# Transformer block on one core: the rest group's v by three small DMAs instead of a gather and a product

## The chip, the cores and the metric

The kernel runs on one core of one Trainium2 chip. The metric is the device time of one execution in microseconds (us). Engines: PE is TensorE (PEld its weight loads), DVE VectorE, ACT ScalarE, POOL GpSimd, SP SyncE, which here only issues DMAs. L803 is line 803 of the kernel.

## The reference

One block of a vision transformer, in fp32: patches of 16 images become 36 tokens each, two class tokens are put in front (38 tokens per image), then causal attention with one head of 128, then a layer of eight experts of which every token gets a weighted sum.

```python
h = tok(x)                                   # 16 images x 38 tokens x 256
xn = layernorm(h)
Q, K, V = xn @ Wq.T + bq, xn @ Wk.T + bk, xn @ Wv.T + bv
attn = softmax(causal(Q @ K.T) * 128 ** -0.5)
h = h + (attn @ V) @ Wo.T + bo
x = layernorm(h)
w = softmax(x @ gate_w + gate_b); w = w * (w >= 0.1); w = w / sum(w)
out = h + sum over e of w[:, e] * (x @ expert_w[e] + expert_b[e])
```

## The kernel before

**Tiles.** 16 images of 38 tokens don't fill tiles of 128 rows evenly. There are five tiles of three images each (`OWN` = 114 rows). The sixteenth image is cut into three pieces (`EXTRA` = 14 rows each, 42 rows in all, four of them empty) that fill rows 114 to 127 of tiles 2, 3 and 4 (`SHARED`). Everything that works row by row treats tiles 2 to 4 as 128 rows. Attention needs the image as a whole, so it has six groups: groups 0 to 4 are the 114 own rows of a tile, group 5 (`REST`) is the 42 rows of the sixteenth image.

**What group 5 needs.** Its q is copied together by ACT (`rest_q`, L489), its k is read in place with a stride. Its v must have its 42 rows on 42 partitions from 0 on. Before the change, ACT gathers the 42 columns of the transposed, normalised input into `xn1_rest` (`rest_x`, L485), PE multiplies them by Wv (`v.5`, L803, two fp32 matmuls, which the trace shows as four), and ACT copies the product out of its bank (`copy_v.5`, L494). The products `v.2` to `v.4` take only the 114 own rows of their tiles.

**Stages.** Per tile: embedding products, layernorm, transpose (`turn1`), q and k, v, scores, `max` on DVE, `exp` on ACT, transpose of the probabilities (`turnp`, L821) and ACT's copy of it (`copy_p`, L504), `pv` (L827) and ACT's copy (`copy_o`), `project` (L832), add and second layernorm (`norm2` on ACT, L515), transpose (`turn2`, L839), its high part copied by ACT (`x2_hi`, L521) and its low part by DVE (`x2_lo`, L550), then the gate and the expert products (`gated`, `expert`: three matmuls each, L700 to L702) and their weighted sum on DVE (`add_y`, L680). The gate's chain runs over ACT, DVE and POOL (`weights`) and ends in `w_stack`, which PE transposes (`turnw`, L845).

**Order.** Nothing is scheduled automatically. The table `ORDER` lists each engine's steps and `BANK_USE` lists who uses each of the eight PSUM banks one after the other; each user of a bank waits until its predecessor's result has been read. Engines run their list strictly in order and wait on semaphores. SP issues the loads, then waits for each tile's last `add_y` and stores it.

Of the kernel before, what the change touches and what calls it, by code (L numbers as in the profile page):

```python
# [10 lines left out]
P = 128  # L11
# [4 lines left out]
DC = D // P  # L16
F = CHANNELS * PATCH * PATCH
FC = F // P
HEAD = 128
# [9 lines left out]
TILES = 5  # L29
OWN = 3 * SEQ  # L30
EXTRA = P - OWN
SHARED = range(2, TILES)
# [4 lines left out]
REST = TILES  # L37
# [32 lines left out]
def _columns(*widths):  # L70
    at, n = {}, 0
    for name, width in widths:
# [38 lines left out]
    "vector": (  # L111
# [16 lines left out]


BANK_USE = (  # L130
# [8 lines left out]
)  # L139


# [24 lines left out]
def build(nc, w_and_x, x_t, rows_in, turn_in, wqkv_in, late_in, onehot_in, eb_in, expert_w, out):  # L166
    ctx = ExitStack()
    with ctx:
        def sb(name, shape, dt=F32):
            return ctx.enter_context(nc.sbuf_tensor(name, shape, dt))  # L170

        def sem(name):
            return ctx.enter_context(nc.semaphore(name))
# [37 lines left out]
        xn1_lo = sb("xn1_lo", [P, DC, TILES, P], F32R)  # L211
        wqk_hi = sb("wqk_hi", [P, DC, 2, HEAD], F32R)
        wqk_lo = sb("wqk_lo", [P, DC, 2, HEAD], F32R)
        xn1_rest = sb("xn1_rest", [P, DC, REST_SLOTS])
        q_rest = sb("q_rest", [P, REST_SLOTS])
        q_t = sb("q_t", [P, TILES, P])
        k_t = sb("k_t", [P, TILES, P])
# [78 lines left out]
        minus_rstd_ready, scaled_ready = sem("minus_rstd_ready"), sem("scaled_ready")  # L296
        xn1_ready, xn2_ready = sem("xn1_ready"), sem("xn2_ready")
        xn1_turned, xn1_t_ready = sem("xn1_turned"), sem("xn1_t_ready")
        xn1_rest_ready, q_rest_ready = sem("xn1_rest_ready"), sem("q_rest_ready")
        wqk_hi_ready, wqk_lo_ready = sem("wqk_hi_ready"), sem("wqk_lo_ready")  # L300
        xn1_hi_ready, xn1_lo_ready, gaps_cleared = sem("xn1_hi_ready"), sem("xn1_lo_ready"), sem("gaps_cleared")
        qk_done, qk_ready, v_done, v_ready = sem("qk_done"), sem("qk_ready"), sem("v_done"), sem("v_ready")
# [43 lines left out]
        def loads(engine, stage, i):  # L346
            if stage == "load_wl":
                c, chunks = WL_CUTS[i]
                engine.dma_start(wl_raw[:, c:c + chunks, :], w_and_x[:, c:c + chunks, :]).then_inc(wl_in[i], 16)
            elif stage == "load_x":  # L350
                at, n = FC * (START[i] - START[RAW_TILES]), FC * SLOTS_OF[i]
                engine.dma_start(x_raw[:, at:at + n], x_t[:, at:at + n]).then_inc(x_in[i], 16)
            elif stage == "load_ew":
                cols = slice(EW_START[i], EW_START[i] + DC * WIDTH[i])
                engine.dma_start(ew_raw[:, cols], expert_w[:, cols]).then_inc(ew_in[i], 16)
            elif stage == "load_rows":
                engine.dma_start(rows[0:TABLE_ROWS, :], rows_in).then_inc(rows_loaded, 16)
            elif stage == "load_turn":
                engine.dma_start(turn[:], turn_in).then_inc(turn_loaded, 16)
            elif stage == "load_wqkv":  # L360
                engine.dma_start(wqkv_raw[:], wqkv_in).then_inc(wqkv_loaded, 16)
            elif stage == "load_late":
                engine.dma_start(late[:], late_in).then_inc(late_loaded, 16)
            elif stage == "load_onehot":
                engine.dma_start(onehot_raw[0:TABLE_ROWS, :], onehot_in).then_inc(onehot_loaded, 16)
            elif stage == "load_eb":
                engine.dma_start(eb_raw[0:EB_ROWS, :], eb_in).then_inc(eb_loaded, 16)

        @block.sync
        def _(sp):  # L370
            for stage, i in steps_of("sync"):
                loads(sp, stage, i)
            for t in range(TILES):
                sp.wait_ge(y_added[t], EXPERTS)
                n = SLOTS_OF[t]
                sp.dma_start(out[START[t]:START[t] + n, :], acc[0:n, 0, t, :]).then_inc(out_stored, 16)
            sp.wait_ge(out_stored, 16 * TILES)
# [61 lines left out]
        def _(act):  # L439
            for stage, i in steps_of("scalar"):  # L440
# [33 lines left out]
                elif stage == "copy_qk":  # L474
# [3 lines left out]
                    for m, to in enumerate((q_t, k_t)):  # L478
# [1 line left out]
                        n = P if len(tiles) > 1 else SLOTS_OF[t]  # L480
                        nc.scalar.activation(to[:, t:t + len(tiles), 0:n], src[:, :, 0:n], ACT.Identity,
                                             bias=biases[:, m:m + 1]).then_inc(qk_ready, 1)
                elif stage == "rest_x":
                    act.wait_ge(xn1_t_ready, TILES)
                    nc.scalar.copy(xn1_rest[:].rearrange("p c (t n) -> p c t n", n=EXTRA),  # L485
                                   xn1_t[:, :, SHARED[0]:TILES, OWN:P]).then_inc(xn1_rest_ready, 1)
                elif stage == "rest_q":
                    act.wait_ge(qk_ready, 2 * len(QK_GROUPS))
                    nc.scalar.copy(q_rest[:].rearrange("p (t n) -> p t n", n=EXTRA),  # L489
                                   of_group(q_t, REST)).then_inc(q_rest_ready, 1)  # L490
                elif stage == "copy_v":
                    n = GROUP_SLOTS[i]
                    act.wait_ge(v_done, i + 1)
                    nc.scalar.copy(v[0:n, i, :], bank_of("v", i)[0:n, 0:HEAD]).then_inc(v_ready, 1)  # L494
                elif stage == "exp":
# [189 lines left out]
        def _(pe):  # L685
# [26 lines left out]
            for stage, i in steps_of("tensor"):  # L712
# [79 lines left out]
                                            c == 0, c == DC - 1)  # L792
                    ins.then_inc(qk_done, 1)
                elif stage == "v":
                    n = GROUP_SLOTS[i]
                    if i == REST:
                        pe.wait_ge(xn1_rest_ready, 1)
                    else:
                        pe.wait_ge(xn1_t_ready, i + 1)
                    b = take_bank("v", i)  # L800
                    for c in range(DC):
                        stat = xn1_rest[:, c, :] if i == REST else xn1_t[:, c, i, 0:n]
                        ins = nc.tensor.matmul(b[0:n, 0:HEAD], stat, wqkv[:, c, 2, :],  # L803
                                               start=c == 0, stop=c == DC - 1)
                    ins.then_inc(v_done, 1)
                elif stage == "scores":
# [16 lines left out]
                elif stage == "pv":  # L823
                    n = GROUP_SLOTS[i]
                    pe.wait_ge(probs_t_ready, i + 1)
                    pe.wait_ge(v_ready, i + 1)
                    nc.tensor.matmul(take_bank("pv", i)[:, 0:n], v[0:n, i, :], probs_t[0:n, i, 0:n], start=True,  # L827
                                     stop=True).then_inc(pv_done, 1)
                elif stage == "project":
# [122 lines left out]
```

## Time and profile before

| what | value |
|---|---|
| time before, median of 3 runs | 66.55 us (66.54 to 66.62) |
| the profiled execution's own time | 66.86 us |
| its span in the trace | 65.1 us |
| PE busy | 61.2 us (94%) |
| DVE, ACT, POOL busy | 49.8, 33.7, 27.7 us |
| granted TensorE clock | full in every slice |
| DMA traffic between 22 us and 56 us | nearly none |

The span runs from the first to the last recorded instruction; 1.76 us of the profiled time lie outside it. Starts are in us from the span's start, durations in us. A PE row's duration includes the time in which its results still drain, so rows overlap: what one matmul costs the queue is the distance from its start to the next start.

### The profile page before, as it was taken

How to read it: one execution, taken by the hardware profiler on the slowest of the kernel's cores; microseconds unless marked ns; L12 is line 12 of the kernel's file. 1: busy time of each engine (PE TensorE's matmuls, PEld its weight loads, DVE VectorE, ACT ScalarE, POOL GpSimd, SP SyncE). 2: the span in 40 equal slices, each digit the busy share in tenths (PEclk: the TensorE clock that was granted, in tenths of full speed). 3: DMA queues.
4: the chain of work that ended last, by engine and by line, in shares of the span. 5: the costliest groups of instructions: out<-in, count | busy, mean ns of one | idle time of the engine just before them, and what ended most of it. 6: DMA issues, size and time to landing. Idle time of an engine off the chain costs nothing.

```text
span 65.1 us, 1334 instructions
## 1 busy us (share of the span) xinstructions
PE 61.2 (94%) x389; PEld 52.5 (81%) x389; DVE 49.8 (77%) x156; ACT 33.7 (52%) x114; POOL 27.7 (43%) x73
## 2 busy tenths in 40 slices
PE   5989999999998999999999999999999999999930
PEld 3648799999997999986778887898798887998920
DVE  0016799999679989999363888997969979989850
ACT  0613779388959498897677564595125031200000
POOL 4000033868029868805840477367483592000000
PEclk9999999999999999999999999999999999999999
DMA  0899999999800000000000000000000000024022
GB/s 0 157 421 403 334 402 397 349 379 419 349 33 0 0 0 0 5 5 0 10 0 0 0 0 0 0 0 5 0 0 0 10 0 0 0 71 147 11 81 81
DMA packets 3157, 6.62 MB, mean 102 GB/s; under 512 B 338, under 2 KB 1614, under 8 KB 3150
## 3 DMA queue, kind: packets, MB, share of 16 engines
q1 hardware_dynamic: 2718, 5.72, 24.8%
q10 hardware_dynamic: 432, 0.82, 3.5%
q8 instruction: 3, 0.05, 0.3%
q14 instruction: 4, 0.03, 0.2%
HBM read 5.91 MB, written 0.63 MB: 100 GB/s over the span
## 4 chain that ended last, share of the span: by engine, by line
PE 89%; DMA 6%; DVE 1%; issue 1%
PE bank L700 16%; PE bank L702 16%; PE bank L701 16%; DMA wl_raw<-w_and_x 6%; PE bank L721 5%; PE bank L803 4%; PE bank L746 4%; PE bank L744 3%; PE bank L832 3%; PE bank L747 3%; PE bank L827 2%; PE bank L839 2%; PE bank L813 2%; PE bank L769 2%; PE bank L787 2%; PE bank L821 1%
## 5 line engine op out<-in xcount | busy, mean ns | idle before, releaser
L700 PE MATMUL bank<-ew_hi,xn_hi 128*128 128x512 f32 (+5 forms) x52 | 19.2, 370 | 0.0
L702 PE MATMUL bank<-ew_hi,xn_lo 128*128 128x512 f32 (+5 forms) x52 | 17.8, 342 | 0.0
L701 PE MATMUL bank<-ew_lo,xn_hi 128*128 128x512 f32 (+5 forms) x52 | 17.8, 342 | 0.0
L680 DVE SCALAR_TENSOR_TENSOR acc<-bank,scaled,acc 128x256 f32<-128x256 f32 (+1 forms) x35 | 15.6, 477 | 1.5 <-ACT acc L540 0.7
L702 PEld LDWEIGHTS bank<-ew_hi,xn_lo 128*128 128x128 f32 (+1 forms) x52 | 9.5, 183 | 1.4
L700 PEld LDWEIGHTS bank<-ew_hi,xn_hi 128*128 128x128 f32 (+1 forms) x52 | 9.7, 186 | 1.1
L701 PEld LDWEIGHTS bank<-ew_lo,xn_hi 128*128 128x128 f32 (+1 forms) x52 | 9.6, 184 | 0.8
L412 POOL TENSOR_TENSOR rstd<-var_eps,minus_half 128x1 f32<-128x1 f32 (+1 forms) x10 | 6.2, 623 | 0.8
L410 POOL TENSOR_SCALAR var_eps<-moments 128x1 f32<-128x1 f32 (+1 forms) x10 | 3.2, 320 | 6.8 <-DVE moments L556 6.5
L446 ACT CAST ew_hi<-ew_raw 128x512 fp32r<-128x512 f32 (+2 forms) x10 | 5.3, 541 | 0.3 <-DMA ew_raw<-expert_w 0.3
L405 POOL TENSOR_TENSOR ew_lo<-ew_raw,ew_hi 128x256 fp32r<-128x256 f32 (+1 forms) x6 | 4.9, 831 | 0.0
L422 POOL TENSOR_SCALAR gate_cols<-gate_cols 128x1 f32<-128x1 f32 (+1 forms) x5 | 1.2, 237 | 8.4 <-DVE picked L648 8.4
L746 PE MATMUL bank<-wl_lo,x_hi 128*128 128x256 f32 x18 | 4.8, 296 | 0.0
L747 PE MATMUL bank<-wl_hi,x_lo 128*128 128x256 f32 x18 | 4.5, 281 | 0.0
L550 DVE TENSOR_TENSOR ew_lo<-ew_raw,ew_hi 128x256 fp32r<-128x256 f32 x10 | 4.4, 471 | 0.0
L544 ACT CAST w_stack_t<-bank 72x128 fp32r<-72x128 f32 (+1 forms) x5 | 1.3, 257 | 5.8 <-PE bank L845 5.8
L714 PE MATMUL bank<-const-bfloat16-1.0 128*128 128x256 bf16 x16 | 3.6, 414 | 0.8 <-PEq L941 0.8
L721 PE MATMUL bank<-wl_raw 128*114 128x256 f32 x12 | 3.7, 431 | 0.3 <-DMA wl_raw<-w_and_x 0.3
L405 POOL TENSOR_TENSOR x_lo<-wl_raw,x_hi 128x228 fp32r<-128x228 f32 x1 | 0.6, 635 | 7.6 <-ACT x_hi L446 7.6
L562 DVE CAST wl_hi<-wl_raw 128x256 fp32r<-128x256 f32 x1 | 0.3, 295 | 4.6 <-DMA wl_raw<-w_and_x 4.6
L446 ACT CAST x_hi<-x_raw 128x384 fp32r<-128x384 f32 x6 | 2.9, 510 | 1.5 <-DMA x_raw<-x_t 1.4
L714 PEld LDWEIGHTS bank<-const-bfloat16-1.0 128*128 128x128 bf16 x16 | 2.2, 142 | 1.7 <-issue 0.7
(115 smaller groups left out, 151.0 us busy)
## 6 DMA issues: line engine op xcount, KB each, us to landing
ew_raw<-expert_w SPq DMA_DIRECT2D x3, 512.0 KB, 10.4
x_raw<-x_t SPq DMA_DIRECT2D x3, 384.0 KB, 7.9
wl_raw<-w_and_x ACTq DMA_DIRECT2D x1, 488.0 KB, 6.4
wl_raw<-w_and_x SPq DMA_DIRECT2D x1, 488.0 KB, 5.7
wqkv_raw<-wqkv_in SPq DMA_DIRECT2D x1, 384.0 KB, 7.6
out<-acc SPq DMA_DIRECT2D x3, 128.0 KB
late<-late_in SPq DMA_DIRECT2D x1, 317.0 KB, 8.2
ew_raw<-expert_w SPq DMA_DIRECT2D x1, 264.0 KB, 8.9
```

The costliest lines, as they stand in the source:

```text
L405: nc.gpsimd.tensor_tensor(of(lo, i), of(raw, i), of(hi, i).bitcast(F32), ALU.subtract).then_inc(part_ready[(stage, "gpsimd")], 1)
L412: nc.gpsimd.tensor_tensor(rstd[0:n, which, i, :], var_eps[0:n, which, i, :], minus_half[0:n, :], ALU.pow).then_inc(rstd_ready[which], 1)
L446: nc.scalar.copy(of(hi, i), of(raw, i)).then_inc(part_ready[(stage, "scalar")], 1)
L550: return nc.vector.tensor_tensor(out_ap, raw, hi.bitcast(F32), ALU.subtract)
L680: nc.vector.scalar_tensor_tensor(out=acc[0:n, chain, t, :], in0=bank_of("y", y)[0:n, at:at + D], scalar=scaled[0:n, t, e:e + 1], in1=befor ...
L700: nc.tensor.matmul(out_ap, stat_hi, mov_hi, start=start, stop=False)
L701: nc.tensor.matmul(out_ap, stat_hi, mov_lo, start=False, stop=False)
L702: return nc.tensor.matmul(out_ap, stat_lo, mov_hi, start=False, stop=stop)
L714: nc.tensor.matmul(bank_of("warm_up", 0)[:, 0:D], one[:, 0:P], one, start=True, stop=True)
L721: nc.tensor.matmul(b[0:OWN, 0:D], wl_raw[:, c, D:D + OWN], wl_raw[:, c, 0:D], start=c == 0, stop=False)
L746: nc.tensor.matmul(b[0:n, 0:D], xh[:, c, :], wl_lo[:, c, :], start=False, stop=False)
L747: nc.tensor.matmul(b[0:n, 0:D], xl[:, c, :], wl_hi[:, c, :], start=False, stop=False)
```

## The change

The gather `rest_x`, the product `v.5`, the copy `copy_v.5` and the buffer `xn1_rest` go. `v.2` to `v.4` and their copies now take all 128 rows of their tiles (`SLOTS_OF` in place of `GROUP_SLOTS`). After its loads SP waits for each of these copies and issues a DMA that moves rows 114 to 127 of that tile's v (14 rows of 512 bytes) to their place in the rest group's v. `pv.5` waits for the three DMAs. The rows of `ORDER` lose the three steps and keep everything else in its place; the banks are dealt anew.

```diff
 "tensor":
-        "project.1 scores.5 turnp.2 expert.3 turnp.3 expert.4 pv.2 v.5 turn2.1 turnp.4 pv.3 expert.5 turnp.5 "
+        "project.1 scores.5 turnp.2 expert.3 turnp.3 expert.4 pv.2 turn2.1 turnp.4 pv.3 expert.5 turnp.5 pv.4 "
...
 BANK_USE = (
-    "embed.0 v.1 qk.2 scores.3 turnp.2 pv.2 turnp.5 pv.5 project.3 y.3 turnw.2 bias.2 y.17 bias.4 y.9",
-    "embed.1 project.0 scores.2 turnp.1 pv.1 scores.4 turnp.3 turn2.1 y.5 bias.1 y.16 turnw.4",
-    "embed.2 turn1.4 v.4 turnp.4 pv.4 project.2 bias.0 y.7 y.20 y.22",
+    "embed.0 v.1 qk.2 scores.3 turnp.2 pv.2 pv.4 project.2 bias.0 y.7 y.20 y.22",
+    "embed.1 project.0 scores.2 turnp.1 pv.1 scores.4 turnp.3 turnp.4 y.5 bias.1 y.16 turnw.4",
+    "embed.2 turn1.4 v.4 turnp.5 turnw.0 project.4 turnw.1 y.10 turnw.3",
...
-        xn1_rest = sb("xn1_rest", [P, DC, REST_SLOTS])
...
         def _(sp):
             for stage, i in steps_of("sync"):
                 loads(sp, stage, i)
+
+            for t in SHARED:
+                sp.wait_ge(v_ready, t + 1)
+                rows_to = slice(EXTRA * (t - SHARED[0]), EXTRA * (t - SHARED[0] + 1))
+                sp.dma_start(v[rows_to, REST, :], v[OWN:P, t, :]).then_inc(v_rest_in, 16)
             for t in range(TILES):
                 sp.wait_ge(y_added[t], EXPERTS)
...
-                elif stage == "rest_x":
-                    act.wait_ge(xn1_t_ready, TILES)
-                    nc.scalar.copy(xn1_rest[:].rearrange("p c (t n) -> p c t n", n=EXTRA),
-                                   xn1_t[:, :, SHARED[0]:TILES, OWN:P]).then_inc(xn1_rest_ready, 1)
...
                 elif stage == "copy_v":
-                    n = GROUP_SLOTS[i]
+                    n = SLOTS_OF[i]
...
                 elif stage == "v":
-                    n = GROUP_SLOTS[i]
-                    if i == REST:
-                        pe.wait_ge(xn1_rest_ready, 1)
-                    else:
-                        pe.wait_ge(xn1_t_ready, i + 1)
+                    n = SLOTS_OF[i]
+                    pe.wait_ge(xn1_t_ready, i + 1)
...
                 elif stage == "pv":
                     n = GROUP_SLOTS[i]
                     pe.wait_ge(probs_t_ready, i + 1)
-                    pe.wait_ge(v_ready, i + 1)
+                    if i == REST:
+                        pe.wait_ge(v_rest_in, 16 * len(SHARED))
+                    else:
+                        pe.wait_ge(v_ready, i + 1)
```

PE's queue around the removed product, before: `pv.2`, `v.5` (two rows), `turn2.1` (two rows), `turnp.4`, `pv.3`.

```order
L827 MATMUL bank0<-probs_t,v 128x114 [waits probs_t_ready,v_ready]
L803 MATMUL bank6<-wqkv_raw,xn1_rest 42x128 [waits scores_ready,xn1_rest_ready]
L803 MATMUL bank6<-wqkv_raw,xn1_rest 42x128
L839 MATMUL bank1<-turn,xn2 128x114 [waits probs_t_ready,xn2_ready]
L839 MATMUL bank1<-turn,xn2 128x114
L821 MATMUL bank2<-turn,probs 114x114 [waits v_ready,probs_ready]
L827 MATMUL bank5<-probs_t,v 128x114 [waits v_ready,probs_t_ready]
```

The same place after the change.

```order
L826 MATMUL bank0<-probs_t,v 128x114 [waits probs_t_ready,v_ready]
L838 MATMUL bank6<-turn,xn2 128x114 [waits scores_ready,xn2_ready]
L838 MATMUL bank6<-turn,xn2 128x114
L817 MATMUL bank1<-turn,probs 114x114 [waits probs_t_ready,probs_ready]
L826 MATMUL bank7<-probs_t,v 128x114 [waits v_ready,probs_t_ready]
```

The two rows of `v.5` are gone; `turn2.1` follows `pv.2` directly and goes to bank 6 instead of bank 1, so that besides `norm2.1` it waits for the reader of `scores.5` and no longer for `copy_p.3`.

PE's queue around `pv.5`, before: `turnp.5`, `pv.4`, the gate product `gated.2`, `pv.5`, `turnw.0`.

```order
L821 MATMUL bank0<-turn,probs 42x42 [waits o_t_ready,rest_ready]
L827 MATMUL bank2<-probs_t,v 128x114 [waits probs_t_ready,v_ready]
L700 MATMUL bank1<-ew_hi,xn2_hi 114x264 [waits xn2_lo_ready]
L701 MATMUL bank1<-ew_lo,xn2_hi 114x264
L702 MATMUL bank1<-ew_hi,xn2_lo 114x264
L700 MATMUL bank1<-ew_hi,xn2_hi 114x264 [waits xn2_lo_ready]
L701 MATMUL bank1<-ew_lo,xn2_hi 114x264
L702 MATMUL bank1<-ew_hi,xn2_lo 114x264
L827 MATMUL bank0<-probs_t,v 128x42 [waits probs_t_ready,v_ready]
L845 MATMUL bank4<-turn,w_stack 72x114 [waits y_added0,w_stack_ready]
```

The same place after the change.

```order
L817 MATMUL bank2<-turn,probs 42x42 [waits v_ready,rest_ready]
L826 MATMUL bank0<-probs_t,v 128x114 [waits o_t_ready,v_ready,probs_t_ready]
L700 MATMUL bank1<-ew_hi,xn2_hi 114x264 [waits xn2_lo_ready,probs_t_ready]
L701 MATMUL bank1<-ew_lo,xn2_hi 114x264
L702 MATMUL bank1<-ew_hi,xn2_lo 114x264
L700 MATMUL bank1<-ew_hi,xn2_hi 114x264 [waits xn2_lo_ready]
L701 MATMUL bank1<-ew_lo,xn2_hi 114x264
L702 MATMUL bank1<-ew_hi,xn2_lo 114x264
L826 MATMUL bank4<-probs_t,v 128x42 [waits y_added0,v_rest_in,probs_t_ready]
L844 MATMUL bank2<-turn,w_stack 72x114 [waits probs_t_ready,w_stack_ready]
```

The order is the same. `pv.5` now waits for the DMAs (`v_rest_in`) and, with bank 4, for the reader of the product that used the bank before (`y_added0`); `pv.4`, now in bank 0, waits for the copy of `pv.2` too.

ACT's queue there, before: `exp.3` and `exp.4`, the gather, `copy_p.2`, `copy_p.3`, `norm2.1`, `copy_v.4`, `exp.5`, `x2_hi.1`.

```order
L498 ACTIVATE probs,row_sum<-scores,minus_max 114x114 [waits scores_ready] x2
L485 COPY xn1_rest<-xn1_t 128x84 [waits xn1_t_ready]
L504 COPY probs_t<-bank0 114x114 [waits probs_turned]
L504 COPY probs_t<-bank1 114x114 [waits probs_turned]
L515 ACTIVATE xn2<-h2,moments 114x256 [waits var2_ready]
L494 COPY v<-bank2 114x128 [waits v_done]
L498 ACTIVATE probs,row_sum<-scores,minus_max 42x42 [waits scores_ready]
L521 CAST xn2_hi<-bank1 128x2x114 [waits xn2_turned]
```

After the change.

```order
L498 ACTIVATE probs,row_sum<-scores,minus_max 114x114 [waits scores_ready] x2
L504 COPY probs_t<-bank0 114x114 [waits probs_turned]
L504 COPY probs_t<-bank1 114x114 [waits probs_turned]
L515 ACTIVATE xn2<-h2,moments 114x256 [waits var2_ready]
L494 COPY v<-bank2 128x128 [waits v_done]
L498 ACTIVATE probs,row_sum<-scores,minus_max 42x42 [waits scores_ready]
L521 CAST xn2_hi<-bank6 128x2x114 [waits xn2_turned]
```

The gather is gone, the copy of v takes 128 rows, and nothing else changes place. DVE's and POOL's queues are the same in both kernels.

## Rows read from the trace of the kernel before

**Rows 1.** The page, engines, clock and chain

```profile
PE 61.2 (94%) x389; PEld 52.5 (81%) x389; DVE 49.8 (77%) x156; ACT 33.7 (52%) x114; POOL 27.7 (43%) x73
...
PEclk9999999999999999999999999999999999999999
...
PE 89%; DMA 6%; DVE 1%; issue 1%
```

**Rows 2.** Timeline of PE: start us, us, engine, line, op, out<-in

```profile
31.54 0.27 PE L827 MATMUL bank<-probs_t,v 114*128 114x114 f32 x1
31.74 0.63 PE L803 MATMUL bank<-wqkv_raw,xn_rest 128*42 128x128 f32 x4
...
32.10 0.27 PE L803 MATMUL bank<-wqkv_raw,xn_rest 128*42 128x128 f32 x1
32.30 0.41 PE L839 MATMUL bank<-turn,xn 114*128 114x114 f32 x2
32.55 0.26 PE L821 MATMUL bank<-turn,probs 114*114 114x114 f32 x1
...
34.95 0.41 PE L827 MATMUL bank<-probs_t,v 42*128 42x42 f32 x2
```

**Rows 3.** Timeline of PE, first products of v and transposes

```profile
22.69 0.38 PE L769 MATMUL bank<-turn,xn 128*128 128x128 f32 x2
22.91 0.60 PE L803 MATMUL bank<-wqkv_raw,xn_t 128*114 128x128 f32 x4
23.34 0.38 PE L769 MATMUL bank<-turn,xn 128*128 128x128 f32 x2
```

**Rows 4.** Timeline of ACT

```profile
30.14 0.25 ACT L485 COPY xn_rest<-xn_t 128x84 f32<-128x84 f32 x1
...
30.94 0.26 ACT L504 COPY probs_t<-bank 114x114 f32<-114x114 f32 x1 [0.40 <-PE bank L821]
31.09 0.51 ACT L515 ACTIVATE xn<-h,moments 114x256 f32<-114x256 f32 x1
31.50 0.26 ACT L494 COPY v<-bank 114x128 f32<-114x128 f32 x1
31.65 0.33 ACT L498 ACTIVATE probs<-scores,minus_max 42x42 f32<-42x42 f32 x1
...
32.75 0.35 ACT L521 CAST xn_hi<-bank 128x228 fp32r<-128x228 f32 x1 [0.68 <-PE bank L839]
...
35.06 0.27 ACT L526 ACTIVATE raw_logits<-bank,minus_rstd 114x8 f32<-114x8 f32 x1 [0.28 <-PE bank L702]
```

**Rows 5.** Timeline at 19.8 us, all engines

```profile
19.82 0.72 DVE L550 TENSOR_TENSOR xn_lo<-xn_t,xn_hi 128x228 fp32r<-128x228 f32 x2
...
20.72 0.19 PEld L700 LDWEIGHTS bank<-xn_hi,wqk_hi 128*128 128x128 f32 x1 [0.33 <-issue]
```

**Rows 6.** Timeline of DVE

```profile
32.30 0.24 DVE L620 TENSOR_SCALAR probs<-probs,row_inv 42x42 f32<-42x42 f32 x1
33.14 0.40 DVE L550 TENSOR_TENSOR xn_lo<-bank,xn_hi 128x228 fp32r<-128x228 f32 x1 [0.61 <-ACT xn_hi L521]
33.45 0.48 DVE L680 SCALAR_TENSOR_TENSOR acc<-bank,scaled,h 114x256 f32<-114x256 f32 x1
```

**Rows 7.** Timeline of POOL

```profile
33.15 0.23 POOL L416 TENSOR_SCALAR minus_rstd<-rstd 114x1 f32<-114x1 f32 x1
```

**Rows 8.** Timeline at the end

```profile
62.48 0.48 DVE L680 SCALAR_TENSOR_TENSOR acc<-bank,scaled,acc 128x256 f32<-128x256 f32 x1 [0.22 <-PE bank L702]
62.99 0.33 SPq L376 DMA_DIRECT2D out<-acc  x1
```

**Rows 9.** Waits: engine line <- releaser: us in total, times, longest

```profile
SPq L168 <- DMA out<-acc: 1.4, 1, 1.4
```

**Rows 10.** DMA issues: size, us to landing

```profile
wl_raw<-w_and_x SPq DMA_DIRECT2D x1, 244.0 KB, 3.8
turn<-turn_in ACTq DMA_DIRECT2D x1, 65.5 KB, 7.2
```

More of the change, by code:

```diff
@@ L298, in build @@
         xn1_turned, xn1_t_ready = sem("xn1_turned"), sem("xn1_t_ready")
-        xn1_rest_ready, q_rest_ready = sem("xn1_rest_ready"), sem("q_rest_ready")
+        v_rest_in, q_rest_ready = sem("v_rest_in"), sem("q_rest_ready")
         wqk_hi_ready, wqk_lo_ready = sem("wqk_hi_ready"), sem("wqk_lo_ready")
@@ L794, in _ @@
                 elif stage == "v":
-                    n = GROUP_SLOTS[i]
-                    if i == REST:
-                        pe.wait_ge(xn1_rest_ready, 1)
-                    else:
-                        pe.wait_ge(xn1_t_ready, i + 1)
+                    n = SLOTS_OF[i]
+                    pe.wait_ge(xn1_t_ready, i + 1)
                     b = take_bank("v", i)
                     for c in range(DC):
-                        stat = xn1_rest[:, c, :] if i == REST else xn1_t[:, c, i, 0:n]
-                        ins = nc.tensor.matmul(b[0:n, 0:HEAD], stat, wqkv[:, c, 2, :],
+                        ins = nc.tensor.matmul(b[0:n, 0:HEAD], xn1_t[:, c, i, 0:n], wqkv[:, c, 2, :],
                                                start=c == 0, stop=c == DC - 1)
```

20 rows, old and new, of tables (BANK_USE, ORDER) are left out of this document.

## The prediction

> **What bounds the kernel now.** I read the page first. PE is busy for 61.2 of 65.1 us, its clock is full in every slice, and the chain that ended last is PE for 89% of the span [rows 1]. The reader should see that PE is not merely busy: it is the chain. The next question is whether PE ever waits for anybody between 31 and 36 us, where the change sits. The timeline of PE there shows rows that follow each other without a gap worth the name [rows 2]; the table of waits has no wait of PE's matmuls there for another engine. So every piece of PE's queue that goes is worth its whole length, as long as what comes after it is ready earlier too. Then I read the timelines of ACT, DVE and POOL around the place, to see how much earlier "ready" is [rows 4, 6, 7], and last the end of the trace, where the only DMAs of this phase give a price for a transfer [rows 8 to 10].
>
> **What is removed.** `v.5` shows four matmuls of 128 columns. The last one of `pv.2` starts at 31.54, `v.5` at 31.74, its fourth at 32.10, `turn2.1` at 32.30 [rows 2]. Passes of this width elsewhere are 0.11 apart: the transposes go from 22.69 to 22.91 for two, the product `v.1` from 22.91 to 23.34 for four [rows 3]. So `v.5` costs 0.56 us from its start to its successor's, of which 0.36 are between its own passes and 0.20 after the last; and 0.20 stand ahead of it where 0.11 are usual. If `turn2.1` could follow `pv.2` at the usual distance it would start at 31.54 + 0.11 = 31.65, and PE would gain 32.30 - 31.65 = 0.65 us.
>
> Three things decide how much of it comes. The first is whether the 0.20 ahead of `v.5` shrinks. Both edges of the 42-column product show 0.20 in place of 0.11 [rows 2], so it belongs to `v.5` by that reading; if it does not, `turn2.1` starts at 31.74 and the gain is 0.56. The Trainium skill says the same of the cause ("TensorEngine Tiling (Array Packing)", Key Properties: a change of tiling mode drains the engine); whether a 42-column product counts as such a change no row here shows. By that rule the gain is 0.65, without it 0.56.
>
> The second is `norm2.1`, which `turn2.1` needs. It ends at 31.09 + 0.51 = 31.60 [rows 4]. It can't come earlier although the gather ahead of it (0.25 us at 30.14) goes: `copy_p.3` in between waits for PE's `turnp.3` until 30.94, as its bracket says [rows 4], and `turnp.3` stands ahead of the change. From the end of a row to PE's start there is a delay that no wait here shows for ACT. The lower bound is 0.03, which SP took after DVE (62.96 to 62.99) [rows 8]. The upper bound is the one place where PE's weight load followed another engine closely: DVE ends at 19.82 + 0.72 = 20.54, PE loads at 20.72, 0.18 later [rows 5]. So `turn2.1` may start at 31.63 to 31.78. Taken with the 31.65 and 31.74 above, it starts between 31.65 and 31.78, and the gain is 0.52 to 0.65. I take 31.70, near the middle, since neither end has a row of the same pair of engines: **a gain of 0.60 us**.
>
> The third is what comes after it. `turnp.4`, `pv.3`, `expert.5` need things that were ready before 31.5. `turnp.5` needs DVE's scaled probabilities, done at 32.30 + 0.24 = 32.54 and not tied to PE [rows 6]; in the new kernel it stands at about 33.07, half a us later. ACT's `x2_hi.1` waited 0.68 for PE [rows 4]; it moves by the 0.60, to 32.15, and ACT is then free, since `exp.5` started at 31.65 and its two rows are over by about 32.1. DVE's `x2_lo.1` waited 0.61 for ACT [rows 6]: it can move by 0.60 and no more. It and `add_y.0` behind it (33.45 + 0.48 = 33.93 before, about 33.33 then) move with the rest [rows 6]. POOL's `minus_rstd` for tile 1 is fixed, at 33.15 + 0.23 = 33.38 [rows 7]; ACT's `scale_l.1`, which needs it, comes from 35.06 down to 34.46 [rows 4], so a whole us remains. Everything later on these engines waits for these or for PE, and moves with them. No load is left to anchor it.
>
> **What is added.** First, `v.2` to `v.4` load 128 columns where they loaded 114. These are 12 passes on PE's path. The upper bound: if a pass grew with its columns, 0.108 x 14/114 = 0.013 each, 0.16 us together. The nearest row is the pair of transposes with 128 columns loaded and 128 moved: 0.11 apart, the same as `v.1` with 114 loaded [rows 3]. So it costs nothing; 0.16 stays for the range. ACT's copies of v go from 114 to 128 partitions with equally many elements on each; the row is 0.26 us [rows 4] and I leave it so.
>
> Second, the three DMAs. SP has nothing else in its queue until the first store at 56 us, so its waits delay nobody. The first two can be issued by 30 us. The third waits for `copy_v.4`, which ends at 31.50 + 0.26 = 31.76 [rows 4], and is issued at 31.79. Nothing in the trace moves 7 KB from SBUF to SBUF. The nearest transfer is the last store, 128 KB: issued at 62.99, 0.33 to issue [rows 8], then SP waited 1.4 for it [rows 9], 1.73 together. The lower bound is that less its data; the upper one is the 244 KB load at the start with 3.8 us, in a full queue [rows 10]. (The 7.2 us of the 65.5 KB load stand behind megabytes of other loads [rows 10]; here the queue is empty.) I take 1.73, since the queue is as empty as it was at the store: landed at 33.52, seen by PE by 33.70 at the latest. `pv.5` stood at 34.95 [rows 2] and then stands at 34.35. There is 0.65 us of cover, so the DMAs cost nothing.
>
> A rule of the Trainium skill speaks against so small a transfer ("DMA: Bandwidth & Descriptors", the table of cost components): about 2.0 us are fixed however few the bytes. The store's 1.73 us is close to it. By the rule the data would be seen at 31.79 + 2.0 + 0.18 = 33.97, still ahead of 34.35, so the sum stays.
>
> Third, `pv.5` now also waits, through bank 4, for `add_y.0`, done at about 33.33 against 34.35. `pv.4` waits through bank 0 for `copy_o.2`, which ACT does ahead of the `copy_p.4` that `pv.4` needs anyway. `gated.2` waits for the same copy. Before, `turn2.1` waited for `copy_p.3`, done at 31.20; now it waits for the reader of `scores.5`, a wait that `v.5` had before and did not stand on. The swap of the other two banks changes no wait that ended last. All of these cost nothing, and would cost at most what their cover lacks.
>
> **The sum.** -0.60 for `v.5`, 0 for the wider v, 0 for the DMAs, 0 for the banks. The profiled execution would take 66.86 - 0.60 = 66.26. It stands 0.31 above the median of 66.55, which lies outside what changes, so the median becomes **65.95 us**.
>
> **The rivals.** (A) The DMA lands late and `pv.5` takes the place of `v.5` as the stall: the side on which the kernel gets slower. `pv.5` stands in PE's queue ahead of `turnw.0` and 25 us of expert products, and the projects of tiles 2 to 4 need its result; all would wait. Above 2.38 us from issue to landing (34.17, seen at 34.35) it begins to cost, above 2.98 us it costs more than the gain. With the 3.8 us of the first load: 34.17 against 31.79 + 3.8 = 35.59, 1.42 lost, net +0.82, 67.4 us. Against it: the queue is idle and the store took 1.73. (B) A landing between 2.4 and 2.9, or a copy on ACT that no longer comes in time for PE, gives back 0.1 to 0.5: about 66.25. For it speaks that several covers are only tenths of a us. (C) The gain is capped at the end: DVE's last add waited only 0.22 us for PE [rows 8]. If DVE's backlog of adds did not move along, PE's 0.60 would be worth 0.22 and the time 66.3. Against it: DVE waited 0.61 just after the place [rows 6], and its later waits are on ACT and PE, so its whole queue moves. (D) Nothing comes of it because `norm2.1` or something like it is late by the full 0.5: 66.55. The row of `norm2.1` speaks against it.
>
> **How the numbers follow.** Forecast 0.69; B and C together 0.15; D 0.06; A 0.10. What can be told from no change is 0.2%, 0.13 us. Of B and C all but 0.01 still count as faster. D and a little of A and B is no change: so faster 0.83, same 0.08, slower 0.09. The forecast's own range is 65.85 to 66.1. The range reaches down to 65.8, since 0.65 may come and ACT is a little freer, and up to 66.45, which takes in B, C and the 0.16 of the wider v, and leaves D and A out.
>
> **What would show it.** In the new profile `turn2.1` starts at 31.65 to 31.78 behind `pv.2`; `turnp.5` near 33.07, `pv.5` near 34.35 without a gap ahead of it; ACT's `x2_hi.1` near 32.15; PE's passes of `v.2` to `v.4` still 0.11 apart; the last matmul 0.6 earlier. A gap ahead of `pv.5` would be A or B; an add at the end that no longer waits for PE would be C; a `turn2.1` at 32.0 or later would mean that I misjudged its wait.

## The result, and the profile after

| | before | after |
|---|---|---|
| median of 21 runs each, us | 66.64 (66.54 to 67.5) | 66.16 (65.86 to 67.34) |
| mean of the same runs, us | 66.72 | 66.39 |
| ratio, 95% interval | | 0.9909 (0.9897 to 0.9921) |
| profiled execution, its span, us | 66.86, 65.1 | 66.07, 64.3 |

By the ratio the kernel is 0.9% faster, 0.61 us. The ratio leaves out disturbed runs, after the change six of the 21, at 66.9 to 67.3 us, and the section on the experiments shows in profiles a delay of that size. The forecast of 65.95 us was a gain of 0.60. By the medians of all runs the gain is 0.48 us, by the means 0.33.

The timeline of PE after the change, at the place of [rows 2] (start us, us, engine, line, op):

```profile
31.25 0.37 PE L826 MATMUL bank<-probs_t,v 114*128 114x114 f32 x2
31.48 0.41 PE L838 MATMUL bank<-turn,xn 114*128 114x114 f32 x2
31.73 0.26 PE L817 MATMUL bank<-turn,probs 114*114 114x114 f32 x1
...
34.13 0.41 PE L826 MATMUL bank<-probs_t,v 42*128 42x42 f32 x2
```

And `pv.2` from its first pass in the profile before:

```profile
31.44 0.37 PE L827 MATMUL bank<-probs_t,v 114*128 114x114 f32 x2
```

`turn2.1` starts 0.23 us behind the first pass of `pv.2`; before it was 0.86 (31.44 to the 32.30 of [rows 2]). That is 0.63 us, and `pv.5` keeps it: 34.13 - 31.25 = 2.88 against 34.95 - 31.44 = 3.51. The rest of the 0.8 us between the two spans lies ahead of the place, where `pv.2` is 0.19 earlier.

ACT after the change, for [rows 4]:

```profile
30.91 0.51 ACT L515 ACTIVATE xn<-h,moments 114x256 f32<-114x256 f32 x1
31.32 0.26 ACT L494 COPY v<-bank 128x128 f32<-128x128 f32 x1
31.47 0.33 ACT L498 ACTIVATE probs<-scores,minus_max 42x42 f32<-42x42 f32 x1
...
31.93 0.35 ACT L521 CAST xn_hi<-bank 128x228 fp32r<-128x228 f32 x1
```

`norm2.1` ends at 31.42 and `turn2.1` starts at 31.48: it followed within 0.06 us. ACT's wait of 0.68 ahead of `x2_hi.1` is gone, and so is DVE's 0.61 [rows 6]: the first row below has no bracket. DVE's last add, the second row, still waits 0.22 us for PE, as in [rows 8]: the whole queue moved.

```profile
32.31 0.40 DVE L550 TENSOR_TENSOR xn_lo<-bank,xn_hi 128x228 fp32r<-128x228 f32 x1
...
61.69 0.48 DVE L680 SCALAR_TENSOR_TENSOR acc<-bank,scaled,acc 128x256 f32<-128x256 f32 x1 [0.22 <-PE bank L702]
```

SP after the change: its three new DMAs from first issue to the end of the last, and the last alone.

```profile
28.55 3.81 SPq L376 DMA_DIRECT2D v<-v  x3
31.61 0.75 SPq L376 DMA_DIRECT2D v<-v  x1
```

A stretch of the same trace (from and to, length, granted clock, DMA share, GB/s): the data of the last one moves between 33.0 and 33.2 us, from 1.4 us behind the start of its issue on.

```profile
33.00:33.20 0.20, 1.00 0.17 36
```

### The profile page after: what moved, and what is told of

It reads as the page before. It is cut to its first block, busy times and chain, and to the rows that moved or that the text cites. A ratio compares the mean times of both kernels' runs of the same rounds, so it can differ in the third digit from the quotient of the medians.

```text
span 64.3 us, 1325 instructions
## 1 busy us (share of the span) xinstructions
PE 60.6 (94%) x385; PEld 52.3 (81%) x385; DVE 49.7 (77%) x156; ACT 33.3 (52%) x112; POOL 27.4 (43%) x73
## 4 chain that ended last, share of the span: by engine, by line
PE 89%; DMA 6%; DVE 1%; issue 0%
PE bank L700 17%; PE bank L702 16%; PE bank L701 16%; PE bank L721 6%; DMA wl_raw<-w_and_x 6%; PE bank L799 3%; PE bank L746 3%; PE bank L744 3%; PE bank L831 3%; PE bank L747 3%; PE bank L826 3%; PE bank L809 2%; PE bank L838 2%; PE bank L769 2%; PE bank L787 1%; PE bank L817 1%
```

## The experiments

Ratios are to the kernel before, run on the same chip in the same job. The changed kernel's own ratio, 0.9909, comes from another job than those of the experiments.

**Without the DMAs** (`no_dma`).

```diff
-            for t in SHARED:
-                sp.wait_ge(v_ready, t + 1)
-                rows_to = slice(EXTRA * (t - SHARED[0]), EXTRA * (t - SHARED[0] + 1))
-                sp.dma_start(v[rows_to, REST, :], v[OWN:P, t, :]).then_inc(v_rest_in, 16)
+            nc.gpsimd.memset(v[:, REST, :], 1.0).then_inc(v_rest_in, 16)
...
-                        pe.wait_ge(v_rest_in, 16 * len(SHARED))
+                        pe.wait_ge(v_rest_in, 16)
```

> The changed kernel without its three DMAs; the rest group's v is filled with ones at the start, so the sixteenth image's attention is left out. Theory (the DMAs are covered): same time as the changed kernel, ratio to before 0.991, pv.5 at the same 2.88 us behind pv.2, last matmul at the same place. Rival (part of the gain is lost to the DMA's landing or to SP's work): faster than the changed kernel by what is lost, 0.1 to 0.3 us, ratio 0.987 to 0.989, and the distance from pv.2 to pv.5 shrinks by as much.

```profile
31.32 0.37 PE L823 MATMUL bank<-probs_t,v 114*128 114x114 f32 x2
...
34.18 0.41 PE L823 MATMUL bank<-probs_t,v 42*128 42x42 f32 x2
```

All six runs lie between 66.13 and 66.37 us. From `pv.2` to `pv.5` it is 34.18 - 31.32 = 2.86 us, against 2.88 with the DMAs. In an execution where they land in time they cost nothing. The ratio, 0.9931 (0.9915 to 0.9947), is even 0.15 us above the changed kernel's. No row accounts for that, and the two come from different jobs, so I don't read differences of this size from one job to another.

**Only the wider v** (`wide_v`): the kernel before with this edit in `v` and in `copy_v`.

```diff
-                    n = GROUP_SLOTS[i]
+                    n = REST_SLOTS if i == REST else SLOTS_OF[i]
```

> The kernel before, with only the products v.2 to v.4 and their copies on 128 rows instead of 114; the gather and v.5 stay. Theory (a pass costs by what it moves, not by what it loads): same time as before, ratio 1.000, passes 0.11 us apart. Rival (a pass grows with the loaded columns): 12 passes x 0.013 = 0.16 us slower, ratio 1.002.

Ratio 1.0006 (0.9991 to 1.0021), which can't tell the two apart. The profiles can. `v.3` and `v.4` in the kernel before, up to `turn2.0`:

```profile
24.40 1.04 PE L803 MATMUL bank<-wqkv_raw,xn_t 128*114 128x128 f32 x8
25.27 0.36 PE L839 MATMUL bank<-turn,xn 114*128 114x114 f32 x2
```

The same with 128 columns loaded:

```profile
24.45 1.07 PE L803 MATMUL bank<-wqkv_raw,xn_t 128*128 128x128 f32 x8
25.36 0.26 PE L839 MATMUL bank<-turn,xn 114*128 114x114 f32 x1
```

0.87 us against 0.91 for eight passes, so 0.005 each, 0.06 us for twelve. Neither my zero nor the 0.16 of the bound.

**The old banks** (`old_banks`): the changed kernel with the eight rows of `BANK_USE` from before, less `v.5`. One of them:

```diff
-    "embed.4 scores.5 turn2.1 y.6 y.8 y.13",
+    "embed.4 scores.5 y.6 y.8 y.13",
```

> The changed kernel with the PSUM banks dealt as before (v.5 struck from its row). Theory (the banks change no wait that ends last): same as the changed kernel, ratio to before 0.991, turn2.1 within 0.05 us of its distance of 0.23 us behind pv.2. Rival (the new deal also bought the 0.2 us by which the changed kernel was already ahead at pv.2 in the profiles): ratio 0.993 to 0.994 and pv.2 near 31.44 instead of 31.25.

Ratio 0.9957 (0.9929 to 0.9985), nine runs from 66.07 to 66.95 us, median 66.26. By the ratios, which come from two jobs, this is 0.3 us slower than the changed kernel. But `no_dma` ran in the same job as this one, with the new banks, and its median was 66.20: 0.06 us apart. The one run at 66.95, which stays in the ratio, is late by the size that the changed kernel's late runs have. The profile has `turn2.1` 0.23 us behind `pv.2` as in the changed kernel, `pv.5` 2.96 behind it instead of 2.88, at a mean granted clock of 0.995. Nothing there shows a loss of 0.3; whether the new deal is worth a tenth is not settled.

**v.5 made twice** (`v5_twice`).

```diff
-                    for c in range(DC):
+                    for turn_no in range(2 if i == REST else 1):
+                        for c in range(DC):
...
```

> The kernel before with the product v.5 made twice in its bank (the second overwrites the first, the result is the same). Theory (v.5's passes lie bare on PE's path): slower by four more passes at 0.12, 0.45 us, ratio 1.007. If the edges of 0.20 us came once per product, the second would cost 0.56 to 0.65 us, ratio 1.0085 to 1.010. Rival (some other engine would have been late anyway): less than 0.3 us, ratio below 1.0045.

```profile
31.71 1.07 PE L804 MATMUL bank<-wqkv_raw,xn_rest 128*42 128x128 f32 x8
32.71 0.42 PE L840 MATMUL bank<-turn,xn 114*128 114x114 f32 x2
```

From start to successor 1.00 us for eight passes against 0.56 for four: the second product costs 0.44, without new edges. The ratio, 1.009 (1.0074 to 1.0106), says 0.49 to 0.71 us, a little more than the place shows; no row shows where the rest arises. Nothing made up for any of it.

**v.5 on 128 columns** (`v5_wide`).

```diff
-        xn1_rest = sb("xn1_rest", [P, DC, REST_SLOTS])
+        xn1_rest = sb("xn1_rest", [P, DC, P])
...
+            nc.gpsimd.memset(xn1_rest[:], 0.0).then_inc(stack_cleared, 1)
...
-                        ins = nc.tensor.matmul(b[0:n, 0:HEAD], stat, wqkv[:, c, 2, :],
+                        ins = nc.tensor.matmul(b[0:P if i == REST else n, 0:HEAD], stat, wqkv[:, c, 2, :],
```

> The kernel before with the product v.5 on 128 stationary columns (the gathered buffer filled up with zeros) instead of 42; its rows 42 to 127 are not used. Theory (the 0.20 us at both edges come from the narrow stationary side): from the last pass of pv.2 to turn2.1 five steps of 0.11 to 0.12, 0.58 us instead of 0.76, and 0.15 to 0.2 us faster than before, ratio 0.997 to 0.998. Rival (the edges come from the switch between kinds of product or from the waits): 0.76 us as before, ratio 1.000.

```profile
31.36 0.37 PE L829 MATMUL bank<-probs_t,v 114*128 114x114 f32 x2
31.57 0.62 PE L805 MATMUL bank<-wqkv_raw,xn_rest 128*128 128x128 f32 x4
32.03 0.36 PE L841 MATMUL bank<-turn,xn 114*128 114x114 f32 x2
32.23 0.26 PE L823 MATMUL bank<-turn,probs 114*114 114x114 f32 x1
```

A product three times as wide is cheaper: from `pv.2` to `turn2.1` 0.67 us instead of 0.86, and `turn2.1` itself takes 0.20 instead of 0.25. Ratio 0.9976 (0.996 to 0.9992). The extra at the edges does belong to the 42-column product. The Trainium skill ("TensorEngine Tiling (Array Packing)", Key Properties) says that a change of tiling mode drains the engine. These rows agree with it if a 42-column product counts as such a change, which no run here shows.

**The dead buffer kept** (`kept_buffer`).

```diff
+        xn1_rest = sb("xn1_rest", [P, DC, REST_SLOTS])
```

> The changed kernel with the unused buffer xn1_rest still allocated, so that all later buffers lie where they lay before. In the three profiles without the buffer the load of x for tile 4 is used at 12.8 to 12.9 us and the second transposes stand at 16.5 to 16.6; in the three with it 13.1 to 13.3 and 16.7 to 16.8. Theory (that is chance of the arrival of loads): same as the changed kernel, ratio to before 0.991, marks anywhere between. Rival (the addresses matter): 0.1 to 0.2 us slower than the changed kernel, ratio 0.993 to 0.994, marks at 13.1 and 16.7.

Ratio 0.9906 (0.9884 to 0.9927), and `pv.2` starts at 31.16 us, no later than in the changed kernel: the buffer's place in memory is not what the profiles differ by ahead of the change. That it is how the loads arrive is my guess and not shown.

The same profile has something that matters more. Below are its `pv.2`, the weight load of `pv.5` and `pv.5`, then the DMA queues of two stretches, 31.5 to 31.9 us and 32.6 to 34.2 (queue, kind: packets, MB, share of 16 engines):

```profile
31.16 0.37 PE L827 MATMUL bank<-probs_t,v 114*128 114x114 f32 x2
...
34.16 0.29 PEld L827 LDWEIGHTS bank<-probs_t,v 42*128 42x128 f32 x2 [0.30 <-issue]
34.20 0.38 PE L827 MATMUL bank<-probs_t,v 42*128 42x42 f32 x2
...
q8 instruction: 1, 0.02, 20.7%
...
q1 hardware_dynamic: 28, 0.01, 2.6%
```

Ahead of `pv.5` the weight load idles for 0.15 us in the changed kernel's profile, here for 0.30, and `pv.5` stands 3.04 us behind `pv.2` instead of 2.88. The copy of the probabilities and `add_y.0`, which it also needs, were done by 33.2, so it waited for the third DMA. That had been issued at 31.50 and landed at about 34.16, 2.66 us later, although all of its packets had moved by 33.2. The section on the probe takes up the packet on `q8`.

**norm2.1 first** (`norm_first`).

```diff
-        "copy_p.3 norm2.1 copy_v.4 exp.5 x2_hi.1 copy_o.2 copy_p.4 copy_o.3 copy_p.5 ew_hi.6 copy_o.4 "
+        "norm2.1 copy_p.3 copy_v.4 exp.5 x2_hi.1 copy_o.2 copy_p.4 copy_o.3 copy_p.5 ew_hi.6 copy_o.4 "
```

> The changed kernel with ACT's norm2.1 ahead of copy_p.3 instead of behind it. In the changed kernel turn2.1 starts 0.13 us after the last pass of pv.2 where 0.10 is usual, and 0.06 after norm2.1's end. Theory (turn2.1 just misses norm2.1, and nothing else waits for it): norm2.1 starts at about 30.7 instead of 30.9, turn2.1 0.10 behind pv.2's last pass, 0.03 us faster, which is not measurable: ratio to before as the changed kernel, 0.991. Rival (the 0.13 is an edge of another kind): 0.13 stays. Second rival: copy_p.3, later by 0.3, holds up pv.3 or turnp.4, whose bank it frees: a gap there of 0.1 us or more, ratio 0.992 to 0.993.

```profile
30.72 0.51 ACT L515 ACTIVATE xn<-h,moments 114x256 f32<-114x256 f32 x1 [0.49 <-DVE moments L556]
```

```profile
31.26 0.37 PE L826 MATMUL bank<-probs_t,v 114*128 114x114 f32 x2
31.47 0.36 PE L838 MATMUL bank<-turn,xn 114*128 114x114 f32 x2
31.66 0.26 PE L817 MATMUL bank<-turn,probs 114*114 114x114 f32 x1
31.76 0.39 PE L826 MATMUL bank<-probs_t,v 114*128 114x114 f32 x2
...
34.96 0.39 PE L826 MATMUL bank<-probs_t,v 42*128 42x42 f32 x2 [0.84 <-issue]
```

From `pv.2` to `pv.3` it takes 0.50 instead of 0.58 us, which fits a `turn2.1` that had just missed `norm2.1` in the changed kernel; it is one profile of each. Ratio 0.9914 (0.9884 to 0.9944), too coarse for 0.08. What mattered more stands in the last row: here `pv.5` waits 0.84 us. The bracket's "issue" means that the profile names nothing that released it; `probe`, below, shows that it was a DMA.

**The rest group's small products filled up** (`pad_rest`).

```diff
-                    stat = q_rest[:] if i == REST else q_t[:, i, 0:n]
+                    stat = q_rest[:, 0:OWN] if i == REST else q_t[:, i, 0:n]
...
-                    nc.tensor.transpose(take_bank("turnp", i)[0:n, 0:n], probs[0:n, i, 0:n],
-                                        ident[0:n, 0:n]).then_inc(probs_turned, 1)
+                    nc.tensor.transpose(take_bank("turnp", i)[0:OWN, 0:OWN], probs[0:OWN, i, 0:OWN],
+                                        ident[0:OWN, 0:OWN]).then_inc(probs_turned, 1)
...
-                    nc.tensor.matmul(take_bank("pv", i)[:, 0:n], v[0:n, i, :], probs_t[0:n, i, 0:n], start=True,
+                    nc.tensor.matmul(take_bank("pv", i)[:, 0:n], v[0:OWN, i, :], probs_t[0:OWN, i, 0:n], start=True,
```

> The changed kernel with the rest group's three remaining small products filled up with zeros: scores.5 with 114 stationary columns, turnp.5 as 114x114, pv.5 over 114 rows; the results are the same. Theory (42-wide products cost 0.09 us extra at each edge): the extra before turnp.5 (0.33 instead of 0.23), before pv.5 (0.22 instead of 0.12) and behind it (0.24 instead of 0.11), before scores.5 (0.31 instead of 0.22) go, 0.3 to 0.4 us in all, less 0.03 for the wider transpose: ratio to before 0.985 to 0.987. Rival (the edges are not from the width): ratio 0.991, distances as they were. The four memsets that POOL gets at the start cost nothing in either.

```profile
34.80 0.39 PE L829 MATMUL bank<-probs_t,v 114*128 114x42 f32 x2 [0.99 <-issue]
```

The kernel fills the columns and rows up with zeros, set at the start by POOL. Three of seven runs lay at 65.4 to 65.5 us, four at 66.5 to 67.0; the ratio of 0.9814 (0.9779 to 0.9848) stands for the first. By the ratios these are 0.63 us below the changed kernel, more than the 0.3 to 0.4 that I had expected from the edges. In its profile `pv.5` waits 0.99 us.

**A probe for the landing** (`probe`).

```diff
...
+                elif stage == "probe":
+                    pool.wait_ge(v_rest_in, 16 * len(SHARED))
+                    nc.gpsimd.memset(landed[:], 0.0)
```

> The changed kernel with one more step on POOL, where it is idle: a memset of one column that waits for the three DMAs. Its start shows when they have landed. The two profiles in which pv.5 visibly waited (0.84 and 0.99 us) had it at 34.96 and 34.80, 3.3 to 3.4 us after the third DMA's issue; one with a wait of 0.17 had it at 34.20, 2.7 us after. Theory (a landing takes 2.6 to 2.7 us as a rule, so that it just makes pv.5 at 34.13): the memset at 34.1 to 34.2. Rival (1.73 us as I estimated, and only late in some executions): the memset at 33.4 to 33.5.

```profile
31.57 0.75 SPq L377 DMA_DIRECT2D v<-v  x1
...
34.84 0.10 POOL L425 MEMSET landed<- 128x1 f32 x1 [1.68 <-DMA v<-v]
...
34.88 0.39 PE L830 MATMUL bank<-probs_t,v 42*128 42x42 f32 x2 [0.71 <-issue]
```

This kernel ran once, in 66.75 us. Stretches of its trace (from and to, length, clock, DMA share, GB/s):

```profile
32.40:32.60 0.20, 1.00 0.37 82
...
32.80:33.00 0.20, 1.00 0.07 15
33.00:33.20 0.20, 1.00 0.10 18
...
33.60:33.80 0.20, 1.00 0.03 3
```

The third DMA was issued at 31.57 and landed at 34.84, 3.27 us later, and `pv.5` started 0.04 us behind that, after a wait of 0.71. The DMA queues of three stretches, 32.3 to 32.7 us, 32.7 to 33.4 and 33.4 to 34.5 (queue, kind: packets, MB, share of 16 engines), show what else moved:

```profile
q8 instruction: 1, 0.02, 18.5%
...
q1 hardware_dynamic: 26, 0.01, 4.7%
...
q1 hardware_dynamic: 2, 0.00, 0.6%
```

Between 32.4 and 32.6 us one packet of 16 KB starts on a queue of the kind "instruction": the chip fetches a block of the program. It takes 18.5% of 16 engines for 0.4 us, which is 1.18 us of one engine. Of the third DMA's 28 packets 26 move on time. Two move 0.6 to 0.8 us later, just when the fetch ends, and the DMA counts as landed 1.0 us after those. The profiles of `norm_first` and `pad_rest`, the other two with a long wait, show the same: the fetch starts between 32.4 and 32.6, 26 packets move before 33.4, two after it.

In the changed kernel's profile the fetch started between 30.4 and 30.6, all 28 packets move by 33.2, and the second DMA had the stragglers (2 packets at 31.4 to 31.8), with time to spare. In `kept_buffer` it started between 31.6 and 31.8 and took 20.7% of 16 engines for 0.4 us, 1.32 us: it ended among the third DMA's packets, which were hardly late, and yet that DMA landed 2.66 us after its issue, about 1.0 behind its last packets. So each late landing that a profile caught has the fetch running beside the DMA's packets. No experiment moves the fetch: that it is the cause is argued from these times, not shown. Over the fourteen kernels' profiles, one of each, the fetch starts anywhere from 30.4 to 33.4 us.

**The DMAs issued late** (`dmas_late`, with the probe).

```diff
-                sp.wait_ge(v_ready, t + 1)
+                sp.wait_ge(v_ready, TILES)
```

> The changed kernel with the same probe, and with all three DMAs issued only after the last copy of v, one behind the other (0.75 to 0.86 us to issue each). Theory (pv.5 waits, and every us of it is lost): third issue at about 33.1, landed 2.6 later at 35.7, pv.5 at 35.7 instead of 34.13, 1.6 us slower than the changed kernel, ratio to before 1.013 to 1.016. Rival (idle time or other engines make up for a part): pv.5 as late, but the end less than 1.2 us later, ratio below 1.009.

```profile
33.53 0.75 SPq L377 DMA_DIRECT2D v<-v  x1
...
35.49 0.10 POOL L425 MEMSET landed<- 128x1 f32 x1 [2.07 <-DMA v<-v]
```

```profile
31.48 0.37 PE L830 MATMUL bank<-probs_t,v 114*128 114x114 f32 x2
...
35.53 0.39 PE L830 MATMUL bank<-probs_t,v 42*128 42x42 f32 x2 [1.11 <-issue]
```

The last of SP's three issues began at 33.53; it landed at 35.49, 2.0 us later, 0.4 after its last data. In this profile the fetch had started between 30.6 and 30.8 and was over before any of the three DMAs. So a landing with no fetch beside it takes 2.0 us, by this one profile, and not the 2.6 that I had expected by now; so the end came 1.2 us late instead of 1.6. Ratio 1.0098 (1.0064 to 1.0131), 1.26 us above the changed kernel; `pv.5` stands 4.05 behind `pv.2` instead of 2.88, 1.17 more. Of a late landing nothing is made up. The 1.26 puts ratios of two jobs together; by the medians it is 1.12.

**The copy of v of tile 4 moved forward** (`early_copy`).

```diff
-        "copy_p.1 copy_qk.2 scale_l.0 copy_o.1 copy_v.2 rest_q.0 gate_exp.0 copy_v.3 exp.3 exp.4 copy_p.2 "
-        "copy_p.3 norm2.1 copy_v.4 exp.5 x2_hi.1 copy_o.2 copy_p.4 copy_o.3 copy_p.5 ew_hi.6 copy_o.4 "
+        "copy_p.1 copy_qk.2 scale_l.0 copy_o.1 copy_v.2 rest_q.0 gate_exp.0 copy_v.3 copy_v.4 exp.3 exp.4 copy_p.2 "
+        "copy_p.3 norm2.1 exp.5 x2_hi.1 copy_o.2 copy_p.4 copy_o.3 copy_p.5 ew_hi.6 copy_o.4 "
```

> The changed kernel with ACT's copy of v of tile 4 straight behind that of tile 3 (29.1 instead of 31.3), so that SP issues the third DMA right behind the second, at about 30.2. Theory (the runs of 66.9 to 67.3 us of the changed kernel and the waits of 0.2 to 1 us ahead of pv.5 are late landings): landed by 33.0, 33.9 when late, pv.5 never waits, all runs between 65.8 and 66.3 us, ratio of all to before 0.990 to 0.991. Rival (the late landings come from something that hits any DMA by several us, or the slow runs have another cause): runs of 67 us stay. What it could cost: exp.3 and exp.4 come 0.15 later, turnp.2 at 29.6 needs exp.2 only, so nothing.

```profile
28.40 2.45 SPq L376 DMA_DIRECT2D v<-v  x3
...
33.98 0.41 PE L826 MATMUL bank<-probs_t,v 42*128 42x42 f32 x2
```

All six runs lie between 65.79 and 66.16 us, ratio 0.9903 (0.9883 to 0.9922). SP's three issues now end at 28.40 + 2.45 = 30.85. The trace has two stragglers as well, at 32.0 to 32.3 us, and `pv.5` at 33.98 doesn't wait for them. Six runs alone prove little, since `kept_buffer` had no late one in six either. Together it is plainer: of the 49 runs of the five kernels that issue the third DMA at about 31.5 us (the changed one, `old_banks`, `kept_buffer`, `norm_first`, `pad_rest`) 13 took 0.9 to 1.7 us longer than the fastest of their kernel and the other 36 at most 0.5; all 18 of `no_dma`, `early_copy` and `pad_early` stay within 0.64.

**Both** (`pad_early`: the edits of `pad_rest` and `early_copy` together).

> The changed kernel with the rest group's small products filled up to 114 (as in pad_rest) and the copy of v of tile 4 moved forward (as in early_copy). The profile of pad_rest had pv.5 waiting 0.99 us for the DMAs, its runs fell to 65.4 and 67.0. Theory: pv.5 would be due at 33.65 there and no longer waits, from scores.5 to turnw.0 0.6 us less than in the changed kernel, all runs near 65.4, ratio to before 0.981 to 0.983. Rival: the wait ahead of pv.5 stays in part, since the landing (33.0 to 33.9) is now needed 0.5 earlier: ratio 0.984 to 0.990 with runs apart from each other.

```profile
31.03 0.38 PE L829 MATMUL bank<-probs_t,v 114*128 114x114 f32 x2
...
32.52 0.26 PE L820 MATMUL bank<-turn,probs 114*114 114x114 f32 x1
32.62 0.39 PE L829 MATMUL bank<-probs_t,v 114*128 114x114 f32 x2
...
33.56 0.31 PE L829 MATMUL bank<-probs_t,v 114*128 114x42 f32 x2
33.70 0.27 PE L847 MATMUL bank<-turn,w_stack 114*72 114x114 f32 x1
```

Ratio 0.9811 (0.9784 to 0.9839), six runs from 65.11 to 65.75 us, median 65.33: 1.3 us below the kernel before, and by the ratios 0.65 below the changed one. From `pv.2` to `turnw.0` 2.67 us instead of 3.22. It beats both kernels.

## Why the prediction was right, point by point

- **PE's queue is the chain, and what leaves it is worth its length.** Right: `v5_twice` loses the second product in full, `dmas_late` loses its wait in full.
- **v.5 costs 0.56 to 0.65 us, and I took 0.60.** The place gave 0.63, inside the bounds; that the 0.60 came so near the measured gain is partly luck, since this miss of 0.03 and the one of 0.06 at the wider v go opposite ways. The part that I left open, whether the 0.20 ahead of `v.5` was its own, was: `v5_wide` takes it away without taking `v.5` away.
- **norm2.1's end decides the start of turn2.1.** Right and small: it followed 0.06 us behind, and `norm_first` wins 0.08 there, by one profile of each.
- **The wider v costs nothing.** It costs 0.06 us (`wide_v`, by its passes). With the 0.63 that makes 0.57, against 0.60 measured.
- **What follows moves along; ACT, DVE, POOL and the end don't cap it.** Right in the profiled execution: no new gap in PE's rows up to `pv.5`, and the last add waits 0.22 us as before.
- **The three DMAs are covered, landing 1.73 us after issue, seen by 33.70 with 0.65 us to spare.** Mis-sized. The landing without a fetch beside it is 2.0 us (`dmas_late`), not the 1.73 of the store. The Trainium skill's rule ("DMA: Bandwidth & Descriptors", the table of cost components) had about 2.0 too; the page gives it for DMAs that GpSimd issues, while SP issues these. And it is not one number: beside a fetch of the program it was 2.66 (`kept_buffer`) and 3.27 us (`probe`). Cover was 0.5 us, so that rival A, which I priced at a landing of 3.8 us and gave 0.10, is at work in some executions: the three profiles that caught it waited 0.7 to 1.0 us at `pv.5`, more than the change gains. The six late runs of 21 fit that. The forecast of 65.95 holds for the others; over all 21 the mean gain is 0.33 us, about half of it. Nothing in the prediction accounts for such a fetch, and it is luck that in most executions it ran at another time.
- **The banks cost nothing.** By the places yes, and against `no_dma` in the same job within 0.06 us; by the ratio of `old_banks`, taken across two jobs, the new deal might be worth up to 0.3 us. Whether it is worth anything stays open.

## What to carry to other kernels

Where one engine's queue is the chain, price an instruction from its start to its successor's start, including what it does to its neighbours: a 42-column product between 128-column ones cost more than a full one. A DMA that replaces a product needs cover for its worst landing, here 3.3 us, and the cheapest cover is to issue it earlier: look for the step that releases it in an in-order queue, and move that forward.

## What the hardware showed that I had not expected

- Small products pay at their edges: filling `v.5` from 42 to 128 columns with zeros saved 0.19 us up to `turn2.1`, filling the three others from 42 to 114 saved 0.61 us together by the ratios of `pad_early` and `early_copy` in one job, 0.68 by the medians (65.33 and 66.01).
- A fetch of 16 KB of program is one packet that takes 0.9 to 1.3 us, at a time that differs by 3 us between these profiles. When it ran beside a small DMA, 2 of that DMA's 28 packets moved only as it ended (`probe`, `norm_first`, `pad_rest`), and the landing came 1.0 us behind the last packet instead of 0.4, also where no packet was late (`kept_buffer`): 2.66 and 3.27 us after the issue instead of 2.0.
- Issuing a DMA of 7 KB from SBUF to SBUF took SP 0.75 to 0.86 us, while that of a store of 128 KB took 0.33.
